# Edge network: message layer 1 of two more groups moved from the first to the second edge phase

## The edit

Groups 12 and 22 join the deferred ones. In the first phase their layer 1 of the message is left out, its TensorE work gone from there, and their turned features are written to DRAM before the two zero fills of their pair are sent (all other features stay behind the fills). In the second phase the features are read back, split again, and layer 1 is done whole ahead of `l2_m(g - 1)`; the group behind each (13 and 23) then also does its layer 1 whole in one step, where other deferred groups do it in two halves over two steps. Where the deferred group is an even one, its message layer is not stored for the pairs that spill (group 22). TensorE's loops over pairs are unrolled, since the bodies now differ. The core of the diff:

```diff
+    BOTH = [12, 22]
+    DEFER = sorted([2 * r + 1 for r in range(NP)] + BOTH)
+    SPILL = [g for g in DEFER if g != 1]
+    def close(i):
+        return DEFER[i] - DEFER[i - 1] == 1
+    def split_half(i, half):
+        return DEFER[i] - (3 if close(i) else 4) + half
+    READY = chunks_by_group(split_half)
+    FEATURES = halves_by_group(lambda i, half: split_half(i - 1, half) - close(i) if i > 1 else -2)
+    USED = chunks_by_group(lambda i, half: DEFER[i] - 2 if close(i) else DEFER[i] - 3 + half)
+    USED[0] = []
...
             for p in range(NP):
+                if later(p, 0):
+                    send(p, 0)
                 zeros(2 * p)
                 zeros(2 * p + 1)
...
-                r, half = g // 2, 1 - g % 2
-                new = r + 2 + g % 2
-                if new < NP:
-                    sp.wait_ge(xlo_ready, KC * (new - 2) + HALF * (half + 1))
-                    features(new, half)
+                for i, half in FEATURES.get(g, []):
+                    features(i, half)
...
+                pe.wait_ge(silu_h, 4 * p if p else 2)
+                if later(p, 0):
+                    for k in range(KC):
+                        l1_h(2 * p + 1, FRONT, k, GE).then_inc(x_used, 1)
+                        turn_odd(p, k)
+                    l2_h(2 * p, GE if p else REST)
+                    pe.wait_ge(silu_h, 4 * p + 2 if p else 2)
+                    odd_rows(range(2))
+                    l2_h(2 * p + 1, GE)
+                    odd_rows(range(2, KC))
                 else:
+                    for k in range(KC):
+                        last = l1_h(2 * p + 1, FRONT, k, GE)
+                    last.then_inc(l1h_front, 1)
+                    l2_h(2 * p, GE if p else REST)
...
+                    for k in range(KC):
+                        layer1(BACK, w1m, k, GE).then_inc(x_used, 1)
+                        turn_odd(p, k)
+                    l2_h(2 * p + 1, GE)
...
+            for g in range(G):
+                for i, k in USED.get(g, []):
+                    l1_b(i, k)
+                l2_m(g + 1)
+                combine(g, g % 2)
+                turn_message(g + 1)
             combine(G, 0)
```

More of the change, by code:

```diff
@@ L61, in gnn_program, with halves_by_group, chunks_by_group @@
     HALF = KC // 2
+    BOTH = [12, 22]
+    DEFER = sorted([2 * r + 1 for r in range(NP)] + BOTH)
+    SPILL = [g for g in DEFER if g != 1]
+    def halves_by_group(at):
+        plan = {}
+        for i in range(1, len(DEFER)):
+            for half in range(2):
+                plan.setdefault(at(i, half), []).append((i, half))
+        return plan
+    def chunks_by_group(at):
+        plan = halves_by_group(at)
+        return {g: [(i, half * HALF + k) for i, half in plan[g] for k in range(HALF)] for g in plan}
+    def close(i):
[6 more added lines that the diff above has]
+    USED[0] = []
     table = nc.dram_tensor("node_table", (TR, F), F32, kind="Internal").ap()
-    x_dram = nc.dram_tensor("x_turned", (NP, 2, P, HALF * GE), F32, kind="Internal").ap()
+    x_dram = nc.dram_tensor("x_turned", (len(DEFER), 2, P, HALF * GE), F32, kind="Internal").ap()
     unit_dram = nc.dram_tensor("unit_dram", (OUT, 3, P, MC * GE), F32, kind="Internal").ap()
@@ L221, in group, with later, evens_now, sent @@
             return G if p < 0 else 2 * pair_at(p) + odd
+        def later(p, odd):
+            return group(p, odd) in DEFER
+        def evens_now(p):
+            return sum(not later(q, 0) for q in range(p))
+        def sent(p, odd):
+            return sum(group(q, o) in SPILL for q in range(NP) for o in range(2) if (q, o) < (p, odd))
+        def parts_out(p):
+            return [HA, HB] if later(p, 0) else [HA, GA, HB]
+        def parts_stored(p):
+            return sum(len(parts_out(q)) for q in range(p))
         c_ident, c_ones, c_mask = sem("c_ident"), sem("c_ones"), sem("c_mask")
@@ L288, in zeros, with send @@
                              zero[:, :].unsqueeze(1).to_broadcast([P, ZR * MC, P])).then_inc(zeroed, 16)
+            def send(p, odd):
+                for half in range(2):
+                    sp.wait_ge(x32_ready, KC * sent(p, odd) + HALF * (half + 1))
+                    sp.dma_start(x_dram[DEFER.index(group(p, odd)), half],
+                                 x32[:, half * HALF:(half + 1) * HALF, :].rearrange("p k e -> p (k e)")).then_inc(spilled[half], 16)
             for b in range(2):
@@ L325, in edges_sp @@
                     sp.wait_ge(taken_h, 2 * at(p - 1, 1) + 2)
-                    sp.wait_ge(silu_m, 2 * p + 2)
-                    for q in range(3):
+                    sp.wait_ge(silu_m, 2 * evens_now(p) + 2)
+                    for q in parts_out(p - 1):
                         sp.dma_start(unit_dram[p - 1, q], units[:, home_first(p - 1), q, :, :]
@@ L330, in edges_sp @@
                 if p < NP - 1:
[L331 to L334, removed]
+                    send(p, 1)
                     sp.wait_ge(turned, KC * at(p, 1) + KC)
@@ L338, in edges_sp, with features @@
             zeros(G)
-            def features(r, half):
+            def features(i, half):
+                if i > 1:
+                    sp.wait_ge(xlo_ready, KC * (i - 2) + HALF * (half + 1))
                 sp.dma_start(x32[:, half * HALF:(half + 1) * HALF, :].rearrange("p k e -> p (k e)"),
-                             x_dram[r, half]).then_inc(x32_in[half], 16)
+                             x_dram[i, half]).then_inc(x32_in[half], 16)
             for half in range(2):
-                sp.wait_ge(spilled[half], 16 * (NP - 1))
+                sp.wait_ge(spilled[half], 16 * len(SPILL))
                 features(1, half)
@@ L350, in edges_sp @@
                 dst_row(g, g, dst_in)
-            sp.wait_ge(xlo_ready, HALF)
             features(2, 0)
-            sp.wait_ge(stored, 16 * 3 * OUT)
+            sp.wait_ge(stored, 16 * parts_stored(OUT))
             sp.wait_ge(zeroed, 16 * (G + 1))
@@ L374, in edges_sp @@
                     sp.wait_ge(gmlo_ready, 2 * (2 * i) + 2)
-                    sp.dma_start(units[:, home(U + i), q, :, :].rearrange("p c e -> p (c e)"), unit_dram[i, q]).then_inc(unit_in[i], 16)
+                    if q in parts_out(i):
+                        sp.dma_start(units[:, home(U + i), q, :, :].rearrange("p c e -> p (c e)"), unit_dram[i, q]).then_inc(unit_in[i], 16)
                 if g == G - 2:
-                    sp.wait_ge(x_used, KC * (G + NP))
+                    sp.wait_ge(x_used, KC * (G + len(DEFER)))
                     early(sp)
@@ L451, in round_chunk @@
                 if out:
-                    if p > 0:
-                        act.wait_ge(spilled[k // HALF], 16 * p)
+                    if sent(p, odd) > 0:
+                        act.wait_ge(spilled[k // HALF], 16 * sent(p, odd))
                     act.activation(x32[:, k, :], bank[:, TURN + k % 2, :], ACT.Copy).then_inc(x32_ready, 1)
@@ L458, in silu_of_h @@
                 first = FRONT
-                if not odd or p < 0:
-                    act.wait_ge(l1h_front, p + 2)
+                if p < 0 or not odd and not later(p, 0):
+                    act.wait_ge(l1h_front, evens_now(p) + 2 if p >= 0 else 1)
+                elif not odd:
+                    act.wait_ge(x_used, KC * i + KC)
                 else:
@@ L477, in silu_of_m @@
                 if p >= U:
-                    act.wait_ge(stored, 16 * 3 * (p - U + 1))
+                    act.wait_ge(stored, 16 * parts_stored(p - U + 1))
                 act.wait_ge(x_used, KC * at(p, odd) + KC)
@@ L504, in edges_act @@
                     silu_of_h(p - 1, 1)
[L505 to L509, removed]
+                if later(p, 0):
+                    for k in range(KC):
+                        round_chunk(p, 1, k, p < NP - 1)
+                    silu_of_h(p, 0)
+                    take_h(p - 1, 1)
+                else:
+                    silu_of_h(p, 0)
+                    take_h(p - 1, 1)
+                    for k in range(KC):
+                        round_chunk(p, 1, k, p < NP - 1)
+                    silu_of_m(p)
                 take_h(p, 0)
@@ L512, in edges_act, with high_chunk, silu_of_b @@
                     for k in range(KC):
[L513 to L519, removed]
+                        round_chunk(p + 1, 0, k, later(p + 1, 0))
+            def high_chunk(i, k):
+                act.wait_ge(x32_in[k // HALF], 16 * i)
+                act.wait_ge(x_used, KC * (G + i - 1) + k + 1)
                 act.activation(x_hl[0][:, k, :], x32[:, k, :], ACT.Copy).then_inc(xhi_ready, 1)
-            def silu_of_b(r):
-                act.wait_ge(x_used, KC * (G + r) + KC)
+            def silu_of_b(i):
+                act.wait_ge(x_used, KC * (G + i) + KC)
                 for c in range(MC):
-                    if r > 0:
-                        act.wait_ge(gmlo_ready, 2 * (2 * r - 1) + c + 1)
-                    act.activation(gm32[:, c, :], bank[:, (BACK if r else FRONT) + c, :], ACT.Silu,
+                    if i > 0:
```

(101 more changed lines are left out.)

## The computation

```python
src = edge_index[0]
dst = edge_index[1]
feat = jnp.concatenate([x[dst], x[src], edge_attr], axis=1)
h = jax.nn.silu(feat @ w_full1.T + b_full1) @ w_full2.T + b_full2
score = jax.nn.sigmoid(_bn(h, gamma_int, beta_int))
m = jax.nn.silu(feat @ w_n1.T + b_n1) @ w_n2.T + b_n2
msg = score * m
out = jax.ops.segment_sum(msg, dst, num_segments=N)
return jax.nn.relu(x + _bn(out, gamma_bn, beta_bn))   # then + x and a layer norm of each row
```

## Baseline

| what | value |
|---|---|
| time, median of 3 (lowest to highest) | 995.48 us (995.46 to 996.38) |
| profiled execution, its own time | 1000.45 us |
| span of its profile | 998.7 us, mean granted TensorE clock 0.968 |
| PE busy | 907.0 us (91%) |
| DVE, ACT, POOL busy | 622.9 (62%), 577.9 (58%), 410.4 us (41%) |
| DMA moved | 220.90 MB, mean 221 GB/s |
| chain that ended last | PE 56%, DMA 22%, POOL 11%, issue 5% |
| its largest lines | PE bank L828 32%, POOL node_table L433 11%, DMA node_table<-sums,cur 10% |

### One profiled run, no edit

The page is one execution under the profiler, slowest core; times in us unless marked ns, Lnnn a source line. Parts: engine busy times, 40 slices in busy tenths (PEclk is TensorE's granted clock), DMA queues, the critical chain, the costliest instruction groups (busy, mean ns, idle before and its releaser), DMA issues.

```text
span 998.7 us, 15376 instructions
## 1 busy us (share of the span) xinstructions
PE 907.0 (91%) x5070; PEld 757.2 (76%) x5070; DVE 622.9 (62%) x1654; ACT 577.9 (58%) x1291; POOL 410.4 (41%) x434
## 2 busy tenths in 40 slices
PE   4999999999999999999999999999715888899993
PEld 4888888888888888888788888888614666787872
DVE  3345554554554555456877787777504997798986
ACT  3354345335435434533866677666414995798997
POOL 5654363353444435300256666665651001233322
PEclk9999999999999999999999999999957999999997
DMA  6729986787586468461377787886557985898995
GB/s 192 222 64 332 340 264 229 249 268 241 159 252 221 145 223 253 150 207 43 93 171 190 202 195 180 205 181 135 64 79 286 414 337 163 317 364 318 329 335 234
DMA packets 126522, 220.90 MB, mean 221 GB/s; under 512 B 11686, under 2 KB 88968, under 8 KB 126464
## 3 DMA queue, kind: packets, MB, share of 16 engines
q1 hardware_dynamic: 97598, 157.53, 47.6%
q0 software_dynamic: 23488, 38.42, 17.8%
q10 hardware_dynamic: 5378, 24.29, 5.9%
HBM read 130.43 MB, written 89.78 MB: 220 GB/s over the span
## 4 chain that ended last, share of the span: by engine, by line
PE 56%; DMA 22%; POOL 11%; issue 5%; DVE 3%; ACT 2%; SPq 0%; ACTq 0%; POOLq 0%; DVEq 0%
PE bank L828 32%; POOL node_table L433 11%; DMA node_table<-sums,cur 10%; PE bank L836 7%; PE bank L812 6%; PE bank L1177 6%; DMA rest<-in_x 5%; DMA rest<-node_table 5%; PE bank L1188 2%; PE bank L1150 1%; PE bank L1184 1%; DMA units<-in_L_gnn_w_n 1%; DMA first<-in_x 0%; DVE bank L1279 0%; DMA first<-node_table 0%
## 5 line engine op out<-in xcount | busy, mean ns | idle before, releaser
L398 POOL DMA_INDIRECT land<-in_x,cur x196 | 189.6, 967 | 58.9 <-issue 52.1
L433 POOL DMA_INDIRECT node_table<-sums,cur x98 | 162.3, 1656 | 102.9 <-DMA node_table<-sums,cur 61.3
L612 DVE TENSOR_TENSOR x_lo<-bank,x_hi 128x512 fp32r<-128x512 f32 (+1 forms) x150 | 101.7, 679 | 156.9 <-ACT x_hi L450 83.1
L450 ACT ACTIVATE x_hi<-bank 128x512 fp32r<-128x512 f32 (+1 forms) x150 | 87.9, 587 | 151.4 <-PE bank L812 151.4
L828 PE MATMUL bank<-x_hi,w1h_hi 128*128 128x512 f32 (+1 forms) x300 | 124.6, 415 | 0.8 <-DVE x_lo L612 0.8
L828 PE MATMUL bank<-x_hi,w1m_hi 128*128 128x512 f32 (+1 forms) x300 | 123.6, 412 | 0.0
L828 PE MATMUL bank<-x_lo,w1h_hi 128*128 128x512 f32 (+1 forms) x300 | 118.4, 395 | 0.0
L828 PE MATMUL bank<-x_hi,w1h_lo 128*128 128x512 f32 (+1 forms) x300 | 118.3, 394 | 0.0
L828 PE MATMUL bank<-x_hi,w1m_lo 128*128 128x512 f32 (+1 forms) x300 | 116.6, 389 | 0.0
L828 PE MATMUL bank<-x_lo,w1m_hi 128*128 128x512 f32 (+1 forms) x300 | 115.9, 386 | 0.0
L1177 PE MATMUL bank<-work,rest 128*128 128x128 f32 x680 | 87.6, 286 | 8.5 <-DMA rest<-in_x 5.4
(11 more groups left out here) (190 smaller groups left out, 2064.4 us busy)
## 6 DMA issues: line engine op xcount, KB each, us to landing
node_table<-zero SPq DMA_DIRECT2D x25, 1024.0 KB, 11.6
rest<-node_table SPq DMA_DIRECT2D x34, 640.0 KB, 11.6
rest<-in_x SPq DMA_DIRECT2D x32, 640.0 KB, 7.0
out_rows<-rest ACTq DMA_DIRECT2D x30, 640.0 KB
x_turned<-x SPq DMA_DIRECT2D x22, 768.0 KB, 3.2
x<-x_turned SPq DMA_DIRECT2D x22, 768.0 KB, 4.3
land<-in_edge_attr SPq DMA_DIRECT2D x24, 512.0 KB, 5.1
drow<-in_dst SPq DMA_DIRECT2D x48, 256.0 KB, 4.5
```

The source lines that it names most:

```text
L398: pool.indirect_dma_start(out=land[0:r, slot, kind, t, :], out_offset=None, in_=x, in_offset=bass.IndirectOffsetOnAxis(ap=cur[0:r, slot, k ...
L433: pool.indirect_dma_start(out=table, out_offset=bass.IndirectOffsetOnAxis(ap=cur2[0:r, g % 2, t:t + 1], axis=0), in_=sums[0:r, g % 2, t, : ...
L450: act.activation(x_hl[0][:, k, 0:n], bank[:, TURN + k % 2, 0:n], ACT.Copy).then_inc(hi_ready, 1)
L612: dve.tensor_tensor(x_hl[1][:, k, 0:n], bank[:, TURN + k % 2, 0:n], x_hl[0][:, k, 0:n].bitcast(F32), ALU.subtract).then_inc(lo_ready, 1)
```

## Forecast, written ahead of the run

It took the first edge phase as bound by TensorE and the second by scatter-adds. 16.7 us gained, less 2 and 2, gave about 12.7 us: 983 us forecast, between 979 and 989, with 0.92 for faster.

## Timing with the edit

Run time went up by 0.88%.

The changed kernel takes 1005.1 us (median of 4, 1003.96 to 1006.84) against 995.55 us (995.46 to 996.38): a ratio of 1.0088, 95% interval 1.0068 to 1.0109, so 9.55 us slower where 12.5 us less was forecast. The span of its profile is 1004.4 us.

A forecast was written before the change was run, and what follows sets the result against it.

The forecast's parts named there:

- The scatters should begin 16.7 us earlier: First edge phase: layer 1 of two groups, 8.35 us each, leaves TensorE, so the scatters begin 16.7 us earlier.
- About 2 us: Shorter first-phase pairs with gathers, spills and fills closer together, plus extra feature loads beside the scatters, cost some 2 us.
- The lead of 8.6 us at group 11: Second phase: layer 1 of group 12 cuts this lead to about 0.3 us, so the added work is just covered.
- group 22 costs about 2 us: Second phase: the lead is back at some 6.6 us by group 21, group 22 asks 8.35: about 2 us delay.
- The way to the other side: Late features stall groups 10 to 13 and 20 to 23, gathers stall both shortened pairs: 999 us; slower given 0.04.

## Review

### Why the prediction was wrong

**The main cause of the slower time.** Message layer 1 of two groups was to leave a TensorE-bound phase (16.7 us less) and be covered, but for 2 us, by TensorE's lead in a phase bound by scatter-adds; a lead is the time that a group's sums lie ready before their scatter begins. The gain did not come, because VectorE, which takes its work in order, was still counting earlier edges and splitting h when TensorE needed the next chunks of features split: in each of the two shortened pairs (those whose even group is deferred) TensorE stopped for 3.4 us and then ran at half the granted clock, 6.3 us in all. The first scatter came 0.36 us earlier, not 16.7. The second phase meanwhile took the moved work and cost 9.3 us, not 2. Together they make 8.94 us at the last scatter, of the 9.55 us measured.

**"The scatters should begin 16.7 us earlier": the step that failed.** It priced TensorE's side alone. The kernel does turn some work round in a shortened pair (ScalarE rounds the odd group's chunks before it makes that pair's silu of h, and VectorE splits them before it splits this h), but VectorE's counting for the pair before, and its split of h of the group before, stay ahead. The 36 matmuls of the message layer had also been the time in which VectorE was free to fall behind. In a normal pair, the turning of the next chunks begins after 36 matmuls of layer 1 and 12 of layer 2 (about 11 us), and in that time VectorE counts earlier edges (4 us) and splits h (2 us). In a shortened pair the chunks are turned from the first matmul on, and VectorE was still counting. TensorE stopped for 3.4 us, and then ran at half the granted clock for some us (six matmuls in 2.56 us instead of 1.39): 8.85 us for work of 5.95. That is 3.4 + 2.9 = 6.3 us for each pair. A second wait, for the split behind the statistics of h, took 1.3 us more. Of its 8.35 us a shortened pair so kept about 0.5: over two pairs, of which one was shortened, 71.33 us instead of 71.84. With the counting moved behind the splits and nothing else changed, each shortened pair got 6.36 us back, the first scatter came at 478.17 us, and the kernel took 992.48 us, ratio 0.995 to the kernel before (interval 0.9924 to 0.9976), where the change as it stands had 1.0088, measured in another set of runs. So taking this cause away is enough to turn the sign. The rows before showed TensorE busy 299.16 of 300 us; they did not show for how long VectorE could be late, and the timeline of VectorE at the place of the removed work would have.

**"About 2 us" for shorter pairs with denser gathers, spills and fills, and the added loads beside the scatters: wrong place and size.** The DMA engines were as busy in the pairs without the stop as in those with it, and TensorE waited for no gather or spill in them. The other part, loads beside scatters, was right in kind: where the sync queue sent two 768 KB feature loads and one of 512 KB in one step, the scatter of a group took 12.1 to 13.4 us, instead of 10.3 to 11.8 in the same steps of the kernels with one feature load there. Where TensorE sets the pace this is hidden; once TensorE is quick enough it shows.

**The lead of 8.6 us at group 11 "just" covers group 12, and group 22 costs about 2 us: the lead was there, what it had to cover was undercounted.** The added matmuls cost what was forecast: four steps 4.1 us longer each (14.25 instead of 10.17 us), 16.3 us in all. Not counted was that the features of group 15, behind the two neighbours 12 and 13, came one step later. ScalarE and VectorE stood up to 7.55 us on them and TensorE lost 6.2 us net in steps 11 to 13. The lead fell to 0.7 us at group 11 and to 0.9 at group 13, had come back to 5.5 us by group 19, and the 8.2 us of group 22 used that up as well: the scatter of group 21 waited for its sums. So from group 11 to group 21 the phase's pace was TensorE's and that of the loads it waited for. With the loads of group 15 a step earlier the steps were 14.24, 10.18 and 10.16 us, the stalls gone. Yet the phase became just 2.2 us shorter from first to last scatter, since the scatters then set its end, two of them (groups 6 and 9) slowed to 13.1 and 12.8 us by loads in the same step.

**The way to the other side**, the prediction's own case against itself, named stalls by late features in the steps of groups 10 to 13 and 20 to 23, and gathers that stall the shortened pairs, with 999 us. Late features did stall steps 11 to 13, none stalled 20 to 23, and the shortened pairs did give back nearly all, but through VectorE's order of work and not through gathers. Giving this 4 in 100 was the error of judgement: all of the gain hung on two pairs of which only TensorE's side had been read.

**Rivals that fell.** With the unrolled code kept but no group deferred, the kernel took 1000.26 us against 997.0 on that chip (ratio 1.0022, interval 0.9998 to 1.0045), and the last scatter came at 751.88 us against 751.03, of which 0.69 us stood already at 132 us: no cost of the new code shows in the edge phases. An effect of up to 0.45% elsewhere in the kernel is not excluded. With the counting moved and the loads of group 15 a step earlier, both at once, the kernel takes 991.37 us (ratio 0.9938, 0.9911 to 0.9965). The last scatter is then 6.7 us earlier than before, against a forecast of 12.7. Of the 16.7 us of TensorE's work, 13.4 arrive at the first scatter (490.30 to 476.88); 2.6 of the missing 3.3 are one wait of 1.3 us left in each shortened pair. From its first scatter to its last the second phase is 6.8 us longer than before, and 5.5 of these lie between the scatters of groups 6 and 10 (48.46 us instead of 42.92), where the two steps with crowded loads are. Spreading those loads was not tried.

### What to carry to other kernels

Work taken off the engine that bounds a phase is worth its time only if the engines that feed it were not using it: before the forecast, lay the timeline of the feeding engines beside the work to be removed, and look for in-order work there (here 4 us of counting and 2 of splitting) that runs just ahead of what the bounding engine will want next. When work is moved from a regular step to a neighbour, check the loads behind it too: a single buffer makes every later load wait for the shifted use, and a load sent to catch up runs beside another. A lead covers added work once; read how much of it is back at each place where it will be needed.

### What the runs showed of the hardware

A stop of TensorE of 3.4 us cost 6.3 us, since the granted clock was 0.50 in the 4 us behind it and 0.66 in the next 4: the wait that the list of waits shows is only about half of its price, and taking the stop away gave 6.36 us back. In the changed kernel's second phase a shorter stop, 2.12 us before 624.44 us, was also followed by a clock of 0.50 (626 to 628 us), while one of 2.01 us before 611.95 us and one of 1.29 us before 209.56 us were followed by matmuls at the full clock; so the length of a stop alone did not tell here what it would cost.

Two feature loads of 768 KB together with one of 512 KB in one step (what the sync queue sends while one group's adds run) lengthened GpSimd's chain of four indirect adds to 12.1 to 13.4 us, where the same steps with one feature load took 10.3 to 11.8, although the adds themselves move only half a megabyte per group. Moving one load into step 9 did it there (10.3 to 12.8 us in one pair of kernels, 10.4 to 12.6 in the other). Two feature loads without the third, in step 16, left the chain at 10.6 to 11.1 us in three kernels of four (12.1 us in the fourth, the changed kernel itself). That it is the third load that makes the difference was not tried alone.
